# Starting the feed-forward's preparations inside the attention's last sequence: a transformer tower on one core

## The diff under test

The reciprocal roots are made in two parts: 28 tiles (sequences 0 to 13) in slots of `body(B-1)`, the last four tiles in step 3 of the feed-forward. The cut of `w1` moves to slot 6 of `body(B-3)` on VectorE, and its two parts are then written by GpSimd, in place of VectorE and ScalarE. Sequence 0 is normalised in slot 8 of `body(B-1)`, transposed in slot 10 and copied out in slot 11; a new hook `next_stage`, between `body(B-1)` and `body(B)`, cuts it, normalises sequence 1, loads the table of Gelu and does `first(0)` on TensorE. So `first(0)` stands in TensorE's order ahead of the last group of heads and the output projection of sequence 15. The class rows are worked on in steps 1 and 2, in other PSUM banks, and the queue copies `hcls` ahead of `wout`. The buffers of the two parts get places of their own, since they now live beside those of the attention. The diff, without the lines that are unchanged:

```diff
...
         xT = sb("xT", [P, 2, T])
+        w1_hi, w1_lo = (sb(n, [P, 2, HID], F32R) for n in ("w1_hi", "w1_lo"))
+        x_hi, x_lo = (sb(n, [P, 2, T], F32R) for n in ("x_hi", "x_lo"))
+        x_cut = sb("x_cut", [P, 2, T])
...
         gT = late[:, 0:2 * HT * T].rearrange("p (r n t) -> p r n t", r=2, n=HT)
-        w1_cut = late[:, 2 * HT * T:2 * HT * T + 2 * HID].rearrange("p (t n) -> p t n", t=2)
...
         w1 = late_part(2, HID)
         w2 = late_part(HT, D)
+        w1_cut = late_part(2, HID)
...
         hid_sb = sb("hid_sb", [P, 2, HID])
-        w1_hi, w1_lo = (sb(n, [P, 2, HID], F32R) for n in ("w1_hi", "w1_lo"))
-        x_hi, x_lo = (sb(n, [P, 2, T], F32R) for n in ("x_hi", "x_lo"))
-        x_cut = sb("x_cut", [P, 2, T])
...
             "o_psum", "o_ready", "oT_ready", "out_psum", "h2_ready",
-            "w_cuts", "w_lows", "w_highs", "x_cuts", "x_lows", "x_highs",
+            "w_cuts", "w_ready", "x_cuts", "x_lows", "x_highs",
...
-        def phase_b(eng, slot, before_loop=None):
+        def phase_b(eng, slot, next_stage, before_loop=None):
...
             body(B - 1, 1, True, True, False, False)
+            next_stage()
...
             step(0, 0, True, False)
             step(1, 1, True, True)
-            with eng.Fori(1, B // 2 - 1) as i:
+            step(2, 0, True, True)
+            step(3, 1, True, True)
+            with eng.Fori(2, B // 2 - 1) as i:
                 if before_loop:
-                    before_loop(i - 1)
+                    before_loop(i - 2)
...
             load(win[:, :, :, :], "win", "win_in")
             sp.wait_ge(s["h2_ready"], B)
-            load(wout[:, :, :, :], "wout", "wout_in")
...
                     .then_inc(s["cls_in"], 16)
+            load(wout[:, :, :, :], "wout", "wout_in")
...
                 gather(b, range(1, NTAB))
             arrived(B - 1)
+            pool.wait_ge(s["w_cuts"], 1)
+            pool.tensor_tensor(w1_lo[:, :, :], w1[:, :, :], w1_cut, ALU.subtract)
+            pool.tensor_copy(w1_hi[:, :, :], w1_cut).then_inc(s["w_ready"], 1)
...
                         .then_inc(s["v_ready"], 1)
+                if isinstance(b, int) and b == B - 1 and k == 11:
+                    transposed(0)
...
                 wait(act, s["oT_ready"], b * GRP + g)
                 act.activation(o_sb[:, :], psum[:, WB, 0:T], ACT.Copy).then_inc(s["o_ready"], 1)
-            phase_b(act, slot)
-            act.preload_act_table(ACT.Gelu)
-            act.wait_ge(s["w_cuts"], 1)
-            act.activation(w1_hi[:, :, :], w1_cut, ACT.Copy).then_inc(s["w_highs"], 1)
...
                 act.activation(x_hi[:, :, :], x_cut[:, :, :], ACT.Copy)\
                     .then_inc(s["x_highs"], 1)
-            transposed(0)
-            x_high(0)
+            def next_stage():
+                x_high(0)
+                act.preload_act_table(ACT.Gelu)
+            phase_b(act, slot, next_stage)
...
                 act.activation(clsT[:, 0, :, :].rearrange("p n b -> p (n b)"),
-                               psum[:, 7, 0:NB], ACT.Copy)
+                               psum[:, 0, 0:NB], ACT.Copy)
                 act.activation(clsT[0:LAST, 1, :, :].rearrange("p n b -> p (n b)"),
-                               psum[0:LAST, 7, P:P + NB], ACT.Copy).then_inc(s["clsT_ready"], 1)
+                               psum[0:LAST, 0, P:P + NB], ACT.Copy).then_inc(s["clsT_ready"], 1)
...
             def hidden():
                 act.wait_ge(s["hid_psum"], 1)
-                act.activation(hid_sb[0:NB, 0, 0:512], psum[0:NB, 0, :], ACT.Gelu)
+                act.activation(hid_sb[0:NB, 0, 0:512], psum[0:NB, 3, :], ACT.Gelu)
                 act.wait_ge(s["hid_psum"], 2)
-                act.activation(hid_sb[:, 1, 0:512], psum[:, 1, :], ACT.Gelu)
-                act.activation(hid_sb[0:NB, 0, 512:HID], psum[0:NB, 2, 0:256], ACT.Gelu)
-                act.activation(hid_sb[:, 1, 512:HID], psum[:, 2, 256:512], ACT.Gelu)\
+                act.activation(hid_sb[:, 1, 0:512], psum[:, 4, :], ACT.Gelu)
+                act.activation(hid_sb[0:NB, 0, 512:HID], psum[0:NB, 5, 0:256], ACT.Gelu)
+                act.activation(hid_sb[:, 1, 512:HID], psum[:, 5, 256:512], ACT.Gelu)\
...
                     act.wait_ge(s["hidT_psum"], j + 1)
-                    both_n = psum[:, j, 0:2 * (NB + P)].rearrange("p (n x) -> p n x", n=2)
+                    both_n = psum[:, 3 + j, 0:2 * (NB + P)].rearrange("p (n x) -> p n x", n=2)
...
                     x_high(b + 1)
-                if isinstance(b, int) and b == 0:
+                if isinstance(b, int) and b == 1:
                     classes()
-                if isinstance(b, int) and b == 1:
+                if isinstance(b, int) and b == 2:
...
                 chain(dve.tensor_scalar(y.bitcast(I32), a.bitcast(I32), -0.5, SEED,
                                         ALU.mult, ALU.add))
-            def roots(tiles=slice(0, TILES), n=P):
+            def roots(tiles=slice(0, TILES), n=P, steps=3):
                 a, b, c, y = (*(st[0:n, x, tiles] for x in range(3)), rstd[0:n, tiles])
-                for x in range(3):
+                for x in range(steps):
...
                     last.then_inc(s["h2_ready"], 1)
+                if isinstance(b, int) and b == B - 3 and k == 6:
+                    dve.wait_ge(s["ffn_in"], 64)
+                    dve.tensor_scalar(w1_cut.bitcast(I32), w1[:, :, :].bitcast(I32), MASK, None,
+                                      ALU.bitwise_and).then_inc(s["w_cuts"], 1)
+                if isinstance(b, int) and b == B - 1:
+                    if k == 0:
+                        dve.wait_ge(s["h2_ready"], B - 2)
+                        variances(EPS_LN, early)
+                    if k in (2, 3, 4):
+                        roots(early, P, 1)
+                    if k == 8:
+                        rows_of(0)
...
                     chain.loop(i, 2 * (1 + GRP) + 30)
-            phase_b(dve, slot, loops)
-            dve.wait_ge(s["h2_ready"], B)
-            variances(EPS_LN)
-            roots()
-            dve.wait_ge(s["ffn_in"], 64)
-            dve.tensor_scalar(w1_cut.bitcast(I32), w1[:, :, :].bitcast(I32), MASK, None,
-                              ALU.bitwise_and).then_inc(s["w_cuts"], 1)
-            dve.wait_ge(s["w_cuts"], 1)
-            dve.tensor_tensor(w1_lo[:, :, :], w1[:, :, :], w1_cut, ALU.subtract)\
-                .then_inc(s["w_lows"], 1)
...
             def logits():
                 dve.wait_ge(s["norms_psum"], 1)
-                dve.tensor_scalar(nrm[:, 0, :], psum[:, 7, 0:NB + 2 * NCLS], 1e-30, None, ALU.max)
+                dve.tensor_scalar(nrm[:, 0, :], psum[:, 5, 0:NB + 2 * NCLS], 1e-30, None, ALU.max)
                 chain(dve.tensor_copy(lg[:, :, :, :].rearrange("p r n b -> p (r n b)"),
-                                      psum[:, 7, P:P + 2 * NB]))
+                                      psum[:, 5, P:P + 2 * NB]))
...
                 dve.tensor_tensor(cls_out, y_cls, hcls[:, :], ALU.add)\
                     .then_inc(s["yc_ready"], 1)
-            rows_of(0)
-            x_parts(0)
-            class_rows()
+            early, last_tiles = slice(0, TC * (B - 2)), slice(TC * (B - 2), TILES)
+            def next_stage():
+                x_parts(0)
+                rows_of(1)
+            phase_b(dve, slot, next_stage, loops)
             def step(b, r, more, before):
                 if more:
-                    rows_of(b + 1)
+                    if not isinstance(b, int) or b not in (0, 1):
+                        rows_of(b + 1)
                     x_parts(b + 1)
                 if isinstance(b, int) and b == 0:
+                    rows_of(2)
+                    class_rows()
+                if isinstance(b, int) and b == 1:
                     products()
-                if isinstance(b, int) and b == 1:
+                if isinstance(b, int) and b == 2:
...
                     results(b - 1)
-                if isinstance(b, int) and b == 1:
+                if isinstance(b, int) and b == 2:
                     routes()
+                if isinstance(b, int) and b == 3:
+                    dve.wait_ge(s["h2_ready"], B)
+                    variances(EPS_LN, last_tiles)
+                    roots(last_tiles)
             def loops(i):
                 if i is None:
-                    chain.done(B // 2 - 2)
+                    chain.done(B // 2 - 3)
...
                     terms(u, 1 - r, 1)
+                if isinstance(b, int) and b == B - 1 and k == 10:
+                    pe.wait_ge(s["h2_ready"], B - 1)
+                    transposes(0)
...
                                                ident[:, :])
                 last.then_inc(s["o_psum"], 1)
-            phase_b(pe, slot)
-            pe.wait_ge(s["w_lows"], 1)
-            pe.wait_ge(s["w_highs"], 1)
...
                     last.then_inc(s["f_psum"], 1)
+            def next_stage():
+                pe.wait_ge(s["w_ready"], 1)
```

(36 more changed lines are left out.)

## The program it belongs to

```python
# 16 sequences of 256 tokens, model width 192, 12 heads of 16
emb = layer_norm(word_e + seg_e + posi_e + modal_e + delay_e + age_e + npi_e)     # tables gathered by id
qkv = emb @ qkv_w.T + qkv_b                            # after a layer norm of h
attn_scores = einsum('bhtd,bhsd->bhts', q, k)
rel_scores = einsum('bhtd,tsd->bhts', q, rel_pos_emb[clip(s - t, -16, 16) + 16])
attn = softmax((attn_scores + rel_scores) * scale)
h = h + (attn @ v) @ out_w.T + out_b
# feed-forward on the layer norm x of h; the first six tokens of each sequence are class tokens
patch_out = gelu(patch_tokens @ fc1_w.T + fc1_b) @ fc2_w.T + fc2_b     # 192 -> 768 -> 192
gate_logits = einsum('bnd,nrd->bnr', l2norm(cls_tokens), l2norm(gate_pair)) + balance_bias
route_probs = softmax(gate_logits); chosen_route = argmax(route_probs)
hid_all = gelu(einsum('bnd,ahd->bnah', cls_tokens, atom_in_w) + atom_in_b)        # five atoms
cls_out = (route candidate of the chosen route, from atom_out_w) * its probability
y = h + concatenate([cls_out, patch_out])
```

## Baseline

| | |
|---|---|
| time, median of three (lowest to highest) | 685.66 us (685.19 to 685.98) |
| the profiled execution's own time | 684.72 us |
| its span | 682.9 us |
| busy, share of the span | PE 85%, PEld 68%, DVE 66%, ACT 60%, POOL 32% |
| shares of the chain that ended last | PE 60%, DVE 16%, ACT 12%, issue 7%, DMA 2%, SPq 2% |

### Profiler output for the unedited kernel

The page is one execution under the profiler, slowest core; times in us unless marked ns, Lnnn a source line. Parts: engine busy times, 40 slices in busy tenths (PEclk is TensorE's granted clock), DMA queues, the critical chain, the costliest instruction groups (busy, mean ns, idle before and its releaser), DMA issues.

```text
span 682.9 us, 15559 instructions
## 1 busy us (share of the span) xinstructions
PE 578.1 (85%) x4578; PEld 464.2 (68%) x4578; DVE 451.6 (66%) x1808; ACT 408.6 (60%) x1290; POOL 215.5 (32%) x149
## 2 busy tenths in 40 slices
PE   2346688998997999999999999999746999999996
PEld 1114466676775767667767767767526699999995
DVE  6694779789889797797897797565645443333322
ACT  3661475868767587687787787787833443333320
POOL 6567746776777777730000000000000000000001
PEclk9997898999999899999999999999986999999999
DMA  1734666566566555641221221212182000000001
GB/s 29 165 41 76 106 157 104 77 104 113 81 106 103 77 101 92 108 93 38 58 55 44 60 53 45 64 49 51 38 318 92 4 21 23 23 23 23 23 23 28
DMA packets 89348, 49.22 MB, mean 72 GB/s; under 512 B 60092, under 2 KB 88396, under 8 KB 89048
## 3 DMA queue, kind: packets, MB, share of 16 engines
q1 hardware_dynamic: 70616, 36.01, 19.8%
q0 software_dynamic: 18688, 12.67, 14.7%
HBM read 32.98 MB, written 15.58 MB: 71 GB/s over the span
## 4 chain that ended last, share of the span: by engine, by line
PE 60%; DVE 16%; ACT 12%; issue 7%; DMA 2%; SPq 2%; DVEq 0%; ACTq 0%
PE psum L1115 12%; PE psum L1273 10%; PE psum L1283 9%; ACT prob L537 5%; PE psum L1136 5%; PE psum L1181 5%; PE psum L1238 5%; PE psum L1106 5%; PE psum L1168 3%; DVE prob L833 2%; PE psum L1243 2%; ACT late L546 2%; DVE shared L715 1%; ACT r_sb L562 1%; PE psum L1123 1%
## 5 line engine op out<-in xcount | busy, mean ns | idle before, releaser
L537 ACT ACTIVATE prob<-prob,smin 128x256 f32<-128x256 f32 x384 | 192.5, 515 | 0.4 <-DVE smin L833 0.4
L833 DVE CUSTOM_DVE_ANT_0 prob<-psum,near 128x256 f32<-128x256 f32 x384 | 142.3, 419 | 44.9 <-PE psum L1106 33.9
L1136 PE MATMUL psum<-ident,prob 128*128 128x128 f32 x768 | 118.5, 278 | 22.7 <-ACT late L546 16.4
L1136 PEld LDWEIGHTS psum<-ident,prob 128*128 128x128 f32 x768 | 90.1, 142 | 41.3 <-ACT prob L537 12.7
L546 ACT ACTIVATE late<-psum 128x512 f32<-128x512 f32 x128 | 76.4, 597 | 17.4 <-PE psum L1136 17.4
L537 ACT ACTIVATION_READ_ACCUMULATOR prob<-prob,smin 128x1 f32 x384 | 80.1, 209 | 0.0
L488 POOL DMA_DIRECT2D by_row<-shared x2 | 1.1, 576 | 249.1 <-DVEq L1013 249.1
L670 ACT ACTIVATE late<-psum 128x512 f32<-128x512 f32 x48 | 28.7, 597 | 77.6 <-PE psum L1273 77.6
L1283 PE MATMUL psum<-shared,late 128*128 128x192 f32 x384 | 65.3, 327 | 0.0
L1283 PEld LDWEIGHTS psum<-shared,late 128*128 128x128 f32 x384 | 62.0, 190 | 0.7 <-issue 0.7
L1115 PE MATMUL psum<-xT,wk 128*128 128x256 f32 x192 | 50.1, 399 | 12.0 <-ACT kT L570 12.0
(11 more groups left out here) (161 smaller groups left out, 1028.0 us busy)
## 6 DMA issues: line engine op xcount, KB each, us to landing
rel_terms<-r_sb SPq DMA_DIRECT2D x48, 252.0 KB, 2.3
near<-rel_terms SPq DMA_DIRECT2D x384, 24.0 KB
near<-in_win SPq DMA_DIRECT2D x1, 3840.0 KB, 12.9
wout<-in_wout SPq DMA_DIRECT2D x1, 2880.0 KB, 10.2
out_y<-h SPq DMA_DIRECT2D x16, 96.0 KB
out_y<-h SPq DMA_DIRECT2D x16, 91.5 KB
shared<-in_w SPq DMA_DIRECT2D x1, 768.0 KB, 5.9
shared<-in_w SPq DMA_DIRECT2D x1, 576.0 KB, 8.0
```

The costliest lines, as they stand in the source:

```text
L537: ins = act.activation(prob[:, m, c, :], prob[:, m, c, :], ACT.Exp, bias=smin[:, m, c:c + 1], scale=-1.0, accum_out=rsum[:, g, c, hg:hg + 1])
L833: last = dve.tensor_tensor_reduce(prob[:, m, c, :], psum[:, S0 + hg, c * T:(c + 1) * T], rel[:, g, c, hg, REL_AT[c]:REL_AT[c] + T], 1.0, B ...
L1136: last = nc.tensor.transpose(psum[:, T0 + k % 2, t * T + c * P:t * T + (c + 1) * P], prob[:, k % RING, c, t * P:(t + 1) * P], ident[:, :])
```

## Forecast, written ahead of the run

No single engine bounds the hand-over; every engine waits for a chain. 11.1 us gained, less 1.8 for the class rows and 1.5 for added attention work, gives 7.8 us: 678.0 us predicted, range 675.0 to 681.5.

## Measured

Change in run time: -1.5%.

The changed kernel takes 675.83 us (median of four, 674.04 to 676.91) against 685.82 us for the kernel before beside it (685.19 to 686.85): ratio 0.985, 95% interval 0.9824 to 0.9876, that is 10.0 us less. The profiled execution took 675.22 us, its span is 673.4 us, 9.5 less than before.

A forecast was written before the change was run, and what follows sets the result against it.

The forecast's parts named there:

- The first product early, and the second step 11 us sooner: At the hand-over: first(0) runs at full clock from about 502.5 us, first(1) starts near 515.6 instead of 526.69, 11 us gained.
- The class rows as a cost of 1.8 us: In the second step: class rows arrive no earlier, their 3.4 us chain precedes the cut, costing TensorE about 1.8 us.
- 1.5 us for the added work inside the attention: Inside the attention: VectorE and GpSimd do more (cut of w1, roots, w1's parts on GpSimd), costing 1.5 us.
- the slower outcome that I named: In the attention's last sequences: GpSimd's w1 passes hold VectorE back, over 10 us longer, about 688 us; chance of slower 0.02.
- The late roots as hidden: In step 3 of the feed-forward: the roots of the four late tiles are hidden under matmuls, costing nothing.

## Looking back

### Why the prediction was right

I predicted 678.0 us (675.0 to 681.5) and measured 675.83 us, 10.0 us under the kernel before, whose hand-over from attention to feed-forward was a chain of 9.8 us on VectorE, ScalarE and TensorE between the last statistics and the first feed-forward matmul. The forecast was a sum: 11.1 us gained because the second step starts sooner, less 1.8 for the class rows, less 1.5 for added work inside the attention, 7.8 in all. The gain at the second step was right in cause and size. That the sum of the rest came out was luck: both costs were wrong, and two others that nearly equal them were missing.

**The main cause.** The change made the preparation behind the last statistics shorter and got the class rows out of its way, and the gain needed both. The preparation is the roots of 32 tiles (3.2 us), w1's cut and low part (2.7 us), and sequence 0's normalising, transposes and cuts. The class rows stood in VectorE's order ahead of sequence 1's rows, and SyncE's queue copied them behind the load of wout, so VectorE had them 11.4 us after the last statistics. With the change, `first(1)`, the first product of the second step, starts 15.0 us after VectorE's copy of the last head instead of 26.1.

That a shorter preparation is worth nothing while the class rows come late is shown twice. The changed kernel with nothing but wout loaded ahead of the class rows again took 684.72 us (ratio to the kernel before 1.0009, 0.9979 to 1.004). The kernel before with only the work on w1 moved took 684.12 us (0.9991, 0.996 to 1.0022), although its first feed-forward matmul came 2.7 us sooner: VectorE then waited 4.12 us for the class rows, with sequence 1's rows behind them. The kernel before had little room there, as its timeline shows:

```profile
521.89 0.66 DVE L781 TENSOR_SCALAR xn<-h,mean,rstd 128x192 f32<-128x192 f32 x2
```

Sequence 1's rows were done at 522.55 us and `first(0)`, the product of sequence 0, ended at 524.21, so the first product could come only some 1.7 us sooner before it met them.

With the class rows out of the way each further piece of the preparation counts: with the roots and sequence 0 behind the statistics the kernel took 682.62 us (ratio 0.9982, 0.9953 to 1.0012), with the roots early 678.38 (0.9928, 0.9892 to 0.9964), with sequence 0 early too 675.83 (0.985, 0.9824 to 0.9876). Two things moved the class rows, their place in VectorE's order and their place on the queue. The queue alone is shown to decide in the changed kernel. In the kernel with roots and sequence 0 behind the statistics VectorE reads them only at 523.15 us and does not wait, so there it is the place on VectorE that helps. No run changed one of the two alone in the kernel before, so what they are worth without a shorter preparation is not shown.

The Trainium skill says, in DMA: Bandwidth & Descriptors, section Queues, rings and completion order, that on each DMA engine "descriptors are consumed in ring order", though a later one may finish its write before an earlier one. The traces agree with the order, as the same six copies reach VectorE 5.3 us after the last statistics when issued ahead of wout's 2.9 MB and 11.1 us when issued 0.4 us behind it.

**The first product early, and the second step 11 us sooner: right.** In the profile `first(0)` started at 500.98 us and ran at full clock in 4.55 us, and `first(1)` began at 514.02 instead of 526.69 us; 1.5 of these 12.7 us are an attention that ended earlier, which leaves 11.1, the term as forecast. But that `first(0)` stands ahead of the last heads is not what pays. Put behind the output projection it gave 675.02 us (ratio 0.9873, the same within the noise), and a stretch across the hand-over shorter by 3.2 us in its profile: there it fills a wait, while ahead of the heads it holds the last statistics back by its own length.

**The class rows as a cost of 1.8 us: wrong, it was 0.** The step had them on VectorE at 518.6 us, finished at 522.0, and TensorE waiting 1.8 us for them behind `first(1)`. It kept the old arrival with the reason that six copies have to be issued. The issues took 3.80 us, but what had set the old arrival was the load of wout in front of them. They arrived at 516.57 us, 1.4 us of it because the statistics ended at 511.31 and not at 512.7, and were finished at 519.95, while TensorE was in `first(1)` until 521.16. So they cost nothing, but only since `first(1)` was slow: in the 4.31 us that it takes at full clock it and the four transposes behind it would have ended near 518.8, and TensorE would have waited some 1.2 us (an estimate from these rows). And the order of the queue, which the prediction did not count as a gain, holds the whole 10 us in this kernel.

**1.5 us for the added work inside the attention: wrong, none is to be seen.** VectorE's additions to `h` for sequences 12 and 13, between which w1's cut and GpSimd's passes fall, lie 25.91 us apart in both profiles, here the kernel before, then the one after:

```profile
444.39 0.56 DVE L883 TENSOR_TENSOR h<-psum,h 128x384 f32<-128x384 f32 x1 [0.51 <-PE psum L1181]
...
470.30 0.56 DVE L883 TENSOR_TENSOR h<-psum,h 128x384 f32<-128x384 f32 x1 [0.51 <-PE psum L1181]
```

```profile
443.95 0.56 DVE L887 TENSOR_TENSOR h<-psum,h 128x384 f32<-128x384 f32 x1 [0.51 <-PE psum L1196]
...
469.86 0.56 DVE L887 TENSOR_TENSOR h<-psum,h 128x384 f32<-128x384 f32 x1 [0.52 <-PE psum L1196]
```

Those for 13 and 14, with the early roots between them, lie 21.53 us apart before and 21.22 after, and from there to the copy of the last head it is 8.74 and 7.97 us. GpSimd took 3.46 us for w1's low part:

```profile
447.99 3.46 POOL L488 TENSOR_TENSOR w_lo<-shared 128x1536 fp32r<-128x1536 f32 x1 [150.32 <-DVE shared L895]
...
448.16 0.42 DVE L837 CUSTOM_DVE_ANT_0 prob<-psum,near 128x256 f32<-128x256 f32 x1
```

VectorE's instructions beside it kept their 0.42 us, so the slower outcome that I named (GpSimd holding VectorE back) did not come.

**The late roots as hidden: wrong by 0.7 us.** The step took the roots of the last four tiles, made in step 3 of the feed-forward, as hidden under matmuls. TensorE waits for sequence 5's rows behind them:

```profile
558.36 0.33 PE L1269 MATMUL psum<-ident,xn 128*128 128x128 f32 x1 [0.69 <-DVE xn L785]
```

**The clock of the second product: left out of the sum.** TensorE works 1.68 us between 510 and 515 us, the granted clock falls to its 1.2 GHz level, and `first(1)` takes 7.14 us. With matmuls in those waits, whose product nobody reads, the clock stayed at 2.4 GHz and `first(1)` took 4.31 us: a term of 2.8 us, or 2.6 beside the 4.55 us of the kernel before.

Over the stretch from the last head's copy to the fourth group of second products: 11.1 gained at `first(1)`, 2.6 lost in it (7.14 against 4.55 before), 0.7 lost to the late roots is 7.8; measured 7.9 (67.9 to 60.0 us). So the sum's 7.8 us was met with two costs that did not show (3.3 us) and two that it lacked (3.3 us), and the missing one of the clock is what hid the class rows. The other 1.5 us of the 9.5 between the spans are the earlier end of the attention. 0.8 us of them is a dip of the clock from 495 to 500 us in the profile of before (sixteen matmuls of the second group of heads in 1.87 us, 1.07 at full clock). Such dips show in some profiles of the variants too, so I count it as scatter. Of the other 0.7 us, 0.4 is already there at the addition for sequence 12 (444.39 and 443.95 us), ahead of all that the change moves; no run isolates a cause.

### What to carry to other kernels

When a chain at a hand-over is shortened, look for the next thing that arrives behind the same event and stands in the same engine's order, here a small copy behind a large load: shortening the chain alone gave nothing in two runs, with the copy out of its way the change gave 10 us. Order a queue by who waits for it first, and date an arrival by what stands ahead of it in the queue, not by the clock time of the old trace. Where work fits into a wait counts for more than how early it can start: ahead of the last heads the product delayed what everyone waited for, behind them it stood in a wait and the time was no longer (675.02 against 675.83 us). And check the clock of what follows a wait: a product that runs slowly can also hide a later arrival.

### What the runs showed of the hardware

- One wait costs twice. TensorE's 5.53 us wait for the class rows made the following 24 matmuls take 6.06 us instead of 3.93, because the granted clock had fallen to 0.50.
- The place of the clock's dips in the attention's tail differs between profiles of nearly the same code: the first product took 4.55 us in the changed kernel and 6.03 in two variants that had done nothing different up to there. That is 1.5 us from one run to another.
- Six small copies issued 0.4 us behind a load of 2.9 MB on the same queue reached their reader about 6.5 us after their last issue (520.28 to 526.81); issued ahead of it, 1.45 us after.
- GpSimd's 3.46 us and 1.47 us passes over 1536 elements in each of 128 partitions cost the VectorE instructions beside them nothing that the trace shows: 0.42 us each, as before.
